# Attention through row-tile transposed scores with the causal border added by mask products on TensorE

### Which function is being tuned?

```python
def _mhsa(X, ...):                                   # attention 1; X normalized to Xn first
    Q = split_heads(Xn @ Wq + bq)                    # K, V alike; split_heads gives (b, 16, 512, 32)
    scores = jnp.einsum('bhqd,bhkd->bhqk', Q, K) / jnp.sqrt(jnp.float32(D_HEAD))
    scores = jnp.where(causal, scores, jnp.float32(-jnp.inf))
    A = jax.nn.softmax(scores, axis=-1)
    AV = jnp.einsum('bhqk,bhkd->bhqd', A, V)
    return AV.swapaxes(-2, -3).reshape(X.shape[:-1] + (D_MODEL,)) @ Wo + bo

def _mha(q, k, v):                                   # attention 2; k = v = ctx
    scores = jnp.einsum('bhqd,bhkd->bhqk', qh, kh) / math.sqrt(hd)
    scores = jnp.where(causal[None, None], scores, jnp.asarray(MASKED_BIAS, scores.dtype))
    return jnp.einsum('bhqk,bhkd->bhqd', jax.nn.softmax(scores, axis=-1), vh)

x = _layernorm(x + _mhsa(x, ...)); x = _layernorm(x + _mha(x, ctx, ctx)); x = _layernorm(x + _moe(x, ...))
```

### Which lines change?

Each unit is computed in two rounds of scores. In the first (S), with queries along the partitions, four heads go side by side in row tiles of 32 partitions, in three passes of high and low halves and without stacking by DMA; the causal border is added by a product with a mask, and VectorE takes the negated maxima of two heads at a time. In the second (T) the scores are computed again transposed, with keys along the partitions, and a fourth pass adds the negated maximum of each query, which was turned into a row first; a mask product adds the border again. ScalarE takes the exponentials of two heads at a time, and the result is used as it is by the product with the values, without turning and copying. Denominators come from products with ones, after VectorE and GpSimd have added blocks. The loop over the batches is written out, the order of all steps comes from a table of positions, projections of q, k and v share one PSUM bank (`misc`), S and T share three pairs of banks, the halves of Wv and Wo are kept in DRAM and loaded by turns, and the layer norms and the routing stay with changed waits. The core of the diff:

```diff
+UNITS = B * 2 * NC_
+SLOT = 12.0
+GAP = 24.0
...
+    for u in range(UNITS):
+        b, a, g = split(u)
+        x = slot_start(u)
+        y = x + SLOT
...
+        for i in range(3):
+            put(x + 4.0 * i, "S", u, i)
+            put(y + 2.0 + 4.0 * i, "T", u, i)
+            put(y + 6.4 + 4.0 * i, "pv", u, i)
+        put(x + 9.4, "max", u)
+        put(x + 10.8, "turn", u)
+        put(y + 10.6, "sum", u, 0)
+        put(y + 14.6, "sum", u, 1)
+        put(y + 14.7, "out", u)
+        put(y + 17.0, "denom", u)
+        if a == 0:
+            put(y + 17.1, "norm", u)
+            put(max(y + 17.5, slot_start(unit(b, 0, NC_ - 1)) + 1.0 + 0.1 * g), "oT", u)
+        else:
+            put(x + 11.0, "tail", u)
+            put(y + 18.6, "back", u)
+            put(y + 18.8, "divide", u)
+    return [step for _, _, step in sorted(at)]
+STEPS = timeline()
...
+PAIRS = 3
+Q_BLOCKS = (((3, 0, S),), ((2, 0, S - P), (0, S - P, P)), ((1, 0, 2 * P),))
+K_BLOCKS = (((0, 0, S),), ((1, 0, S - P), (3, S - P, P)), ((2, 0, 2 * P),))
+MASKED_COLS = ((S - P, S), (S - 2 * P, S), (P, 2 * P))
...
-                elif kind == "scores":
-                    g, qi, j = n // (NT * HG), n // HG % NT, n % HG
-                    buf, k = stack_use(a, g)
...
-                    pe.wait_ge(exped, b * (2 * HEADS) + (a * HEADS + n - 3 + PRIME))
-                    cols = P * (qi + 1)
-                    nc.tensor.matmul(s_bank[n % 4][:, 0:cols], stack["q", buf][:, j, qi * P:(qi + 1) * P],
-                                     stack["k", buf][:, j, 0:cols], start=True, stop=True).then_inc(scored, 1)
-                elif kind == "probsT":
-                    qi = n // HG % NT
-                    pe.wait_ge(exped, b * (2 * HEADS) + (a * HEADS + n + 1 + PRIME))
-                    transposed(b, step, [probs[n % PROBS][:, kb * P:(kb + 1) * P] for kb in range(qi + 1)])
...
+                elif kind == "S":
+                    if i == 0:
+                        pe.wait_ge(part_lo, max(KQ["k", n, 0], KQ["q", n, 0]) + 1)
+                    both = [take_pair("S", n, i, h) for h in range(2)]
+                    banks = [both[j // 2][:, j % 2, :] for j in range(HG)]
+                    for qi, at, width in Q_BLOCKS[i]:
+                        for q_half, k_half in (("hi", "hi"), ("hi", "lo"), ("lo", "hi")):
+                            for j in range(HG):
+                                rows = slice(j * DH, (j + 1) * DH)
+                                nc.tensor.matmul(banks[j][:, at:at + width], part["q", q_half, n % 3][rows, qi * P:(qi + 1) * P],
+                                                 part["k", k_half, n % 3][rows, 0:width],
+                                                 start=(at == 0 and q_half == k_half), stop=False,
+                                                 skip_group_check=True, tile_position=(j * DH, 0))
+                    lo, hi = MASKED_COLS[i]
+                    above = mask_bf[:, :] if hi - lo == P else mask_bf[:, :].unsqueeze(1).to_broadcast([P, 2, P])
+                    for j in range(HG):
+                        dst = banks[j][:, lo:hi]
+                        last = nc.tensor.matmul(dst if hi - lo == P else dst.rearrange("p (r n) -> p r n", n=P), ident_bf[:, :], above,
+                                                start=False, stop=True, skip_group_check=True)
+                        if j % 2 == 1:
+                            last.then_inc(s_filled, 1)
+                elif kind == "turn":
+                    bank = take_misc(step)
+                    pe.wait_ge(m_ready, n + 1)
+                    transposed(bank, [max_cols[:, qi, :] for qi in range(NT)]).then_inc(misc_filled, 1)
+                elif kind == "T":
+                    if i == 0:
+                        if n == 0:
+                            pe.wait_ge(pick_ready, 1)
+                        pe.wait_ge(max_copied, n + 1)
+                    both = [take_pair("T", n, i, h) for h in range(2)]
+                    banks = [both[j // 2][:, j % 2, :] for j in range(HG)]
+                    for kb, at, width in K_BLOCKS[i]:
+                        for p in range(4):
+                            for j in range(HG):
+                                rows = slice(j * DH, (j + 1) * DH)
+                                cols = slice(kb * P, (kb + 1) * P)
+                                left_op = pick[rows, :] if p == 3 else part["k", ("hi", "hi", "lo")[p], n % 3][rows, cols]
+                                right_op = (maxT[n % 2] if p == 3 else part["q", ("hi", "lo", "hi")[p], n % 3])[rows, S - width:S]
+                                nc.tensor.matmul(banks[j][:, at:at + width], left_op, right_op, start=(at == 0 and p == 0), stop=False,
+                                                 skip_group_check=True, tile_position=(j * DH, 0))
+                    for j in range(HG):
+                        for _, at, _ in K_BLOCKS[i]:
+                            last = nc.tensor.matmul(banks[j][:, at:at + P], mask_bf[:, :], ident_bf[:, :],
+                                                    start=False, stop=True, skip_group_check=True)
+                        if j % 2 == 1:
+                            last.then_inc(t_filled, 1)
+                elif kind == "pv":
...
+                    pe.wait_ge(exped, n * 6 + i * 2 + 2)
+                    v = ctxv if a else vals
+                    for kb, at, width in K_BLOCKS[i]:
                         for j in range(HG):
+                            head = g * HG + j
+                            last = nc.tensor.matmul(o_bank[j * DH:(j + 1) * DH, S - width:S], v[:, kb, head * DH:(head + 1) * DH],
+                                                    probs[i][n % 2][:, j, at:at + width], start=(i == 0), stop=(i == 2),
+                                                    skip_group_check=True, tile_position=(0, j * DH))
                     last.then_inc(pv_done, 1)
+                elif kind == "denom":
+                    bank = take_misc(step)
+                    pe.wait_ge(summed_dve, n + 1)
+                    pe.wait_ge(summed_pool, n + 1)
+                    for src, lo in ((p0[n % 2], 0), (p2, 2 * P)):
+                        for j in range(HG):
+                            last = nc.tensor.matmul(bank[j * DH:(j + 1) * DH, lo:S], ones[:, 0:DH], src[:, j, :], start=(lo == 0), stop=(lo != 0),
+                                                    skip_group_check=True, tile_position=(0, j * DH))
+                    last.then_inc(misc_filled, 1)
...
-                elif kind == "scores":
-                    g, qi, j = n // (NT * HG), n // HG % NT, n % HG
-                    cols = P * (qi + 1)
-                    act.wait_ge(maxed, b * (2 * HEADS) + (a * HEADS + n + 1))
...
-                    act.activation(probs[n % PROBS][:, 0:cols], s_bank[n % 4][:, 0:cols], ACT.Exp,
-                                   bias=neg_max[g % 2][:, qi, j:j + 1], scale=-1.0,
-                                   accum_out=denom[g % 2][:, qi, j:j + 1]).then_inc(exped, 1)
-                elif kind == "probsT" and n % 2 == 1:
-                    wait_filled(act, b, step)
-                    if a or n >= TURNED:
-                        act.wait_ge(pv_done, b * (2 * UNITS) + (a * UNITS + (n - TURNED) // HG + 1))
-                    cols = P * (n // HG % NT + 1)
-                    act.activation(probsT[n % TURNED][:, 0:cols], bank[:, 0:cols], ACT.Copy).then_inc(free, 1)
+                elif kind == "T":
+                    if i == 0 and n >= 2:
+                        wait_misc(act, ("denom", n - 2, 0))
+                    if i == 2 and n >= 1:
+                        wait_misc(act, ("denom", n - 1, 0))
...
+                    width = 2 * P if i == 2 else S
+                    for h in range(2):
+                        act.wait_ge(t_filled, n * 6 + i * 2 + h + 1)
+                        act.activation(probs[i][n % 2][:, heads(h), :], pair_of("T", n, i, h)[:, :, 0:width], ACT.Exp,
+                                       scale=SCALE).then_inc(exped, 1)
...
-                elif kind == "scores":
-                    g, qi, j = n // (NT * HG), n // HG % NT, n % HG
-                    cols = P * (qi + 1)
-                    s = s_bank[n % 4][:, 0:cols]
-                    first = BIG if a == 0 else least[:, qi // (NT - 1):qi // (NT - 1) + 1]
-                    dve.wait_ge(scored, b * (2 * HEADS) + (a * HEADS + n + 1 + PRIME))
-                    settle(dve)
-                    dve.tensor_tensor_reduce(s, s, mask[:, S - cols:S], -SCALE, first, ALU.add, ALU.min,
-                                             neg_max[g % 2][:, qi, j:j + 1]).then_inc(maxed, 1)
-                elif kind == "probsT" and n % 2 == 0:
-                    wait_filled(dve, b, step)
-                    if a or n >= TURNED:
-                        dve.wait_ge(pv_done, b * (2 * UNITS) + (a * UNITS + (n - TURNED) // HG + 1))
-                    cols = P * (n // HG % NT + 1)
```

(163 more changed lines are left out.)

933 lines of the change are left out of this document (457 added, 476 removed).

### Where does the old version spend its time?

The page is one execution under the profiler, slowest core; times in us unless marked ns, Lnnn a source line. Parts: engine busy times, 40 slices in busy tenths (PEclk is TensorE's granted clock), DMA queues, the critical chain, the costliest instruction groups (busy, mean ns, idle before and its releaser), DMA issues. The chain is left out here.

```text
span 1684.6 us, 30684 instructions
## 1 busy us (share of the span) xinstructions
PE 1280.7 (76%) x9288; PEld 1035.1 (61%) x9288; DVE 1009.1 (60%) x2404; ACT 900.6 (53%) x2070; POOL 702.0 (42%) x698
## 2 busy tenths in 40 slices
PE   5777787778777787777777761099999999999960
PEld 4565556555456565456665541098888888888850
DVE  4364576364676364675564762077777777777746
ACT  3363563463563463563562650077777777777740
POOL 2010321720321720321721323656767767777644
PEclk9799779798879788899899875599999999999985
DMA  7230413230413230413331211379999999999968
GB/s 228 64 96 16 120 39 103 67 98 11 117 42 106 63 94 16 116 42 109 82 85 32 74 28 53 102 215 273 275 280 281 281 278 277 274 274 284 278 129 299
DMA packets 117306, 240.07 MB, mean 143 GB/s; under 512 B 27152, under 2 KB 33040, under 8 KB 117136
## 3 DMA queue, kind: packets, MB, share of 16 engines
q1 hardware_dynamic: 79568, 156.63, 30.6%
q0 software_dynamic: 37568, 81.36, 20.4%
HBM read 134.95 MB, written 52.63 MB: 111 GB/s over the span
## 5 line engine op out<-in xcount | busy, mean ns | idle before, releaser
L823 ACT ACTIVATE probs<-s_bank,neg_max 128x384 f32<-128x384 f32 (+3 forms) x512 | 268.0, 526 | 173.5 <-DVE neg_max L932 166.7
L640 PE MATMUL ring<-ident,probs 128*128 128x128 f32 x1280 | 272.1, 322 | 113.9 <-ACT probs L823 112.0
L1141 POOL DMA_INDIRECT residual_sum<-y,slots x128 | 240.4, 1878 | 126.6 <-ACT y L1254 107.1
L640 PEld LDWEIGHTS ring<-ident,probs 128*128 128x128 f32 x1280 | 171.4, 159 | 175.3 <-issue 85.2
L691 PE MATMUL s_bank<-stack_k,stack_q 96*128 96x384 f32 (+3 forms) x512 | 227.9, 463 | 27.5 <-DMA stack_q<-part_q_lo 11.3
L1168 PE MATMUL ps_gu<-exT_hi,gu_hi 128*128 128x256 f32 x768 | 223.5, 291 | 0.0
L1168 PE MATMUL ps_gu<-exT_hi,gu_lo 128*128 128x256 f32 x768 | 218.2, 284 | 0.0
L1168 PE MATMUL ps_gu<-exT_lo,gu_hi 128*128 128x256 f32 x768 | 218.1, 284 | 0.0
L1282 DVE TENSOR_TENSOR gu_lo<-gu,gu_hi 128x1536 fp32r<-128x1536 f32 x64 | 112.5, 1758 | 173.8 <-ACT gu_hi L1217 173.8
L932 DVE CUSTOM_DVE_ANT_0 s_bank<-s_bank,mask,least 128x128 f32<-128x128 f32 (+3 forms) x256 | 137.6, 555 | 75.3 <-PE s_bank L691 73.0
L932 DVE CUSTOM_DVE_ANT_0 s_bank<-s_bank,mask 128x128 f32<-128x128 f32 (+3 forms) x256 | 123.8, 503 | 65.4 <-PE s_bank L691 53.4
(11 more groups left out here) (176 smaller groups left out, 2657.3 us busy)
## 6 DMA issues: line engine op xcount, KB each, us to landing
gu<-in_gate_up SPq DMA_DIRECT2D x64, 768.0 KB, 8.3
stack_q<-part_q_hi SPq DMA_DIRECT2D x256, 64.0 KB, 2.4
dn<-in_down SPq DMA_DIRECT2D x64, 256.0 KB, 4.1
stack_k<-part_k_hi SPq DMA_DIRECT2D x192, 64.0 KB
stack_k<-part_k_lo SPq DMA_DIRECT2D x128, 64.0 KB
dn<-in_down SPq DMA_DIRECT2D x64, 128.0 KB, 5.5
stack_q<-part_q_lo POOLq DMA_DIRECT2D x80, 64.0 KB, 2.3
xin<-in_x SPq DMA_DIRECT2D x4, 1024.0 KB, 5.6
```

The lines of the kernel that those rows point to most:

```text
L640: last = nc.tensor.transpose(bank[:, P * i:P * (i + 1)], src, ident[:, :])
L823: act.activation(probs[n % PROBS][:, 0:cols], s_bank[n % 4][:, 0:cols], ACT.Exp, bias=neg_max[g % 2][:, qi, j:j + 1], scale=-1.0, accum_ou ...
L1141: pool.indirect_dma_start(acc[e % 2], bass.IndirectOffsetOnAxis(ap=slots[:, e, t:t + 1], axis=0), y[e % 2][:, t, :], None, compute_op=ALU. ...
```

### What were the times without the change?

| what | value |
|---|---|
| time, median of 3 (lowest to highest) | 1675.07 us (1670.85 to 1679.79) |
| the profiled execution: time, span | 1686.17 us, 1684.6 us |
| granted TensorE clock, mean of the span | 0.873 of full speed |
| busy: PE, PEld, DVE, ACT, POOL | 1280.7, 1035.1, 1009.1, 900.6, 702.0 us |
| score products (L691), x512 | 227.9 us busy |
| turning of probabilities (L640), x1280 | 272.1 us busy |
| exponentials (L823), x512 | 268.0 us busy |

### What did the forecast say?

No engine was full; a chain over engines with waits bound the 1050 us attention stage. Saving 190 us of TensorE work plus decoupling, four batches go from 252 to about 190 us each, 250 us off 1685: 1425 us, range 1270 to 1600.

### Faster or slower?

Change in run time: +1.2%.

The changed kernel takes 1701.68 us (median of 4 runs, 1700.32 to 1705.18), the kernel before 1677.43 us in the same session; the ratio is 1.012 with a 95% interval of 1.009 to 1.0151. It is slower by about 1%, where 1425 us was forecast. Its profiled execution has a span of 1698.6 us, against 1684.6 us before.

The account below looks back on a forecast made before the run.

Parts of the forecast that it names:

- the 19 us: TensorE's scores, turning and values per unit in the old attention, taken as (227.9 + 272.1 + 2 x 54.4) / 32 us.
- The 13 us for the new unit: TensorE's new attention unit: about 7 us for S and T, perhaps 6 us for masks, values and denominators.
- The seven passes of scores: S and T on TensorE: 7 passes of 1280 columns per unit, about 7 us if row tiles run side by side.
- three pairs of banks would still make it wait: Attention stage: TensorE still waits for readers of the three S and T bank pairs; no size given.
- row tiles side by side: Score products on TensorE run together like column tiles; rival one after another: near 1950 us, slower 0.13.
- the lighter ScalarE: Attention stage: ScalarE, like VectorE, was to lose about a third of its work.
- experts and final norm stay as they are: After the attention stage, slot stores, experts and final norm are untouched; only the first 1050 us can move.

### Why was the prediction wrong?

**The forecast.** It put the stage 250 us shorter: 190 us of TensorE work saved, 6 us in each of 32 units (19 us before, 13 us after), and 60 us of waits gone because larger pieces decouple the engines.

**Main cause: there was no TensorE work to save.** The step that failed is the 19 us. It added the busy times of scores, turning and values, 227.9, 272.1 and 2 x 54.4 us, over 32 units. Those are times in which at least one product of a group is under way, and in the kernel before the groups are interleaved and overlap: TensorE's groups add up to some 1050 us, where the whole engine is busy for 779 us in the stage. Counted from one product's start to the next, the same three groups cost 14.3 us a unit; at full clock (time at the half clock, 1.2 GHz of 2.4, counted half) they cost 11.6 us, of which turning is 4.57 us (0.114 us a product) and not 272.1 / 32 = 8.5 us. With every turning product issued twice, TensorE's work at full clock grew by 0.115 us for each one added, which bears the price out.

The 13 us for the new unit came nearly true, but in part by luck. The seven passes of scores were put at 7 us and measured 5.5 us: row tiles do run four abreast, and the price had taken the 0.40 us that a 512-column product lasts, where a new one can start every 0.23 us. Mask products, values and denominators were put at 6 us and measured 6.4 us, and the turning of the maxima and of the outputs, 1.0 us, was in neither sum. With all of these a unit takes 12.9 us at full clock, before 12.1 us: dearer by 0.8 us, not cheaper by 6. The mask products (2.41 us a unit), the pass that adds the maxima (0.97 us), the denominators (1.43 us) and the turning of the maxima (0.58 us) took all that turning had cost and a little more. TensorE's work in the stage went from 654 to 696 us at full clock (27 us of it in the units, 15 us in the other products), and its busy time from 779 to 780 us.

The Trainium skill says in Perfetto Trace Analysis, Identifying the Most-Contended Engine, that the busy share of matmuls is not a good measure of how close TensorE is to roofline, because products are pipelined. The trace agrees that they are pipelined: in the kernel before one turning product lasts 322 ns on the profile's page, and from one start to the next it takes 114 ns at full clock.

**Second failure: work taken from TensorE was counted as time.** It passes on only in part, in both kernels. Without the mask products the changed kernel had 72 us less work at full clock and was 27 us faster; with turning issued twice the kernel before had 147 us more and was 45 to 48 us slower. The rest turns into waits for the engines that read the banks, or into granted clock. Even a saving of 190 us, had it been there, would by these two shares (27/72 and 45/147) have given some 60 to 70 us; that is an estimate from the two runs.

**Third: the waits did not go.** TensorE's idle time from the first to the last product is 235 us, before 234 us. The forecast said that three pairs of banks would still make it wait, and gave them no price. The waits lie in other places: 56 us for VectorE's maxima, 28 us for GpSimd's part of the denominators, 27 us for ScalarE's exponentials, where 112 us were for exponentials before. With the maxima taken over half the columns they took VectorE 85 us less and the kernel took 1655.4 us, 46 us less at the same TensorE work: reading the scores is a part of what sets the pace. With the projections of q and k moved into the waits for it, the kernel gained only 8 to 12 us and the idle time fell by 8 us: a wait filled at one place came back at another.

The equal totals hide that waits did go in one part and grew in another. Outside the four changes from attention 1 to attention 2 of a batch the stage became 81 us shorter, with 114 us idle instead of 165 and 34 us of half-clock loss instead of 87. From one batch to the next the first scores of neighbouring units are now 22 us apart, where they were 60 to 64 us apart before. At those four changes the stage became 84 us longer (300 to 384 us), with 121 us idle instead of 69. Nearly all of the waits for GpSimd and for the exponentials lie there (23 of 28 us and 24 of 27 us), and so does all of a wait of 21 us for the next batch's normalized x. In three of the four, GpSimd is busy 44 to 47 us, in the kernel before 7 us. That this work and the order of the steps are what lengthens the changes is argued from the trace and not shown: no run moved them.

**What made it slower rather than equal.** TensorE's first product starts at 31.1 us, before at 13.6 us. GpSimd, which takes its steps in the order of the table, had the addition of a bias ahead of the first inverse deviation, and that addition waits for constants from DRAM. With these two swapped and nothing else, the kernel took 1686.1 us, 16 us less, with a ratio to the kernel before of 1.0022 (0.9997 to 1.0047). By the ratios (1.012 and 1.0022) that is 16 of the 20 us of the slowdown, and what is left cannot be told from none.

**The account.** In the profiled executions the last attention product ends 20 us later: 17.5 us by the start, 42.0 us by more work, -40.7 us by less half-clock loss, 1.5 us by idle time. Half-clock loss is the time that the same work would not have needed at the full clock. That the last three nearly cancel is arithmetic of this case, not a law; the tail behind the stage gave back some 6 us of the 20, so that the span grew by 14 us.

**Right were** row tiles side by side, the lighter ScalarE (508 to 309 us busy in the stage), and that experts and final norm stay as they are. VectorE, which was to lose about a third as well, lost a ninth (582 to 519 us). What this lightening was worth by itself no run shows; that VectorE's time still counts is shown by the 46 us that the shorter maxima gave.

**Open.** No single wait was found that sets the pace of a unit. A cut on VectorE passed on by about a half (46 of 85 us), one on TensorE by somewhat over a third (27 of 72 us). That this is the chain of one unit over four engines, score, maximum, turning, second score, exponential, denominator, is argued from these shares and not shown. Against it as the whole answer stands that where unit follows unit TensorE is itself nearly full: two units from 497.4 to 541.7 us take 44.3 us, 39.0 of them busy, at a granted clock of 1.00.

### What carries over to other kernels?

Price what a change removes from TensorE by the distance from one product's start to the next, at the clock of that stretch, never by adding the busy times of groups that are interleaved: here they gave 19 us where 14.3 us were spent, or 11.6 us at full clock. When no engine is full, ask of each microsecond saved whether the engine will then wait or slow its clock; issuing the work twice in the old kernel is a cheap hint of how much of it passes on, though not a bound on what its removal gives. Ask it stage by stage: here the total idle time stayed the same while it shrank where unit follows unit and grew at the changes between the attentions. And in a program with one order for all engines, look at what the first steps of each in-order engine wait for: one early wait for constants cost 16 us.

### What did the runs show of the hardware?

- The granted clock moved with the work that was added or taken away. In the kernel before, with turning issued twice, the clock of the first 1070 us rose from 0.84 to 0.93; in the changed kernel without mask products it fell from 0.88 to 0.85. Two stretches of the changed kernel (columns: stretch, length, busy with count of PE, PEld, DVE, ACT, POOL, then granted clock, DMA share, GB/s): in the first, over a change between the attentions, TensorE is busy 65 of 100 us and the mean clock is 0.77; in the second, where unit follows unit, it is busy 90 of 100 us at 1.00.

```profile
350.00:450.00 100.00, 64.78 (x497) 37.06 (x495) 53.48 (x112) 22.04 (x36) 46.65 (x43) 0.77 0.14 44
460.00:560.00 100.00, 89.96 (x1000) 59.72 (x999) 47.99 (x77) 36.29 (x52) 18.16 (x18) 1.00 0.13 43
```

- Four products in row tiles of 32, 512 columns each, take 0.23 us from one set of four to the next, the same as one product of 512 columns over all 128 rows: a factor of 4. Over a whole unit, with shorter sets and the starts of bursts, the 7 passes of 1280 columns take 5.5 us at full clock and not the 4.0 us that 0.23 us for 512 columns would give, which makes the factor some 2.9; that is an estimate from these two numbers. The Trainium skill gives 3.07 for four row tiles of 512 columns (TensorE: Matmul & The Clock Gate, Measured speedup vs the span model). The factor of 4 measured here for full sets in a stream differs from it, and for this case the measurement decides.
- The mask products are not tiled, each serves one head, and they are dear: the 16 of the second, transposed round of scores, 128 columns in bfloat16 over 128 rows, take 0.072 us each from start to start, the 12 of the first round (four of them of 256 columns) 0.105 us each. Together they make 2.41 us a unit, about as much as all three passes of the first round (2.44 us) for four heads.
